# A macaron block on one core: the first q/k stack loaded from two DMA queues, and the second half's k and value projections interleaved with the first blocks of row maxima

### What does this kernel compute?

```python
x = x + 0.5 * ffn(layernorm(x))
x = x + attention(layernorm(x))
x = x + 0.5 * ffn(layernorm(x))
```

```python
qkv = x @ W_qkv_v.T @ W_qkv_u.T
scores = einsum('bhtd,bhsd->bhts', q, k) / sqrt(8)
y = softmax(scores) @ v
return y @ W_o_v.T @ W_o_u.T
```

### Which lines change?

Four things are different, all in the opening of the attention.

1. `load_stacks(0)` on SP becomes `load_first_stack`, called by SP for a = 0 and by ACT for a = 1, six DMAs each. ACT calls it behind `part1(3)` and before it normalises its tiles of the second half.
2. In it the six loads of q (three for each queue) wait only for the stores of q, and those of k for the stores of k, where all twelve waited for all stores.
3. PE projects 4 and 5 (q of the second half) before block 0 as before, and 6 and 7 (its k) behind blocks 0 and 1.
4. PE projects the values 2 and 3 behind blocks 2 and 3, not 8 and 9, into banks 4 and 5, not 6 and 7; it waits for ACT's part 0 of projections 4 and 5, not 6 and 7.

```diff
--- before.py
+++ after.py
@@ -366,9 +366,40 @@
         mpart_of = lambda c: mpart[:, 0:3 * MBLOCKS].rearrange("p (a c j) -> p a c j", a=2, c=3)[:, :, c, :]
 
 
-        v_bank = lambda i: bank[(2, 3, 6, 7)[i]]
+        v_bank = lambda i: bank[(2, 3, 4, 5)[i]]
         values_src = lambda i: v_bank(i).rearrange("p (c g h d) -> p g c h d", c=4, g=HEADS // GH, h=GH)
         values_dst = lambda i, g: v_all5[:, i // 2 * GH + g, 4 * (i % 2):4 * (i % 2) + 4, :, 0:HD]
+
+        def stack_rows(a, part):
+
+            first = HALF * a + HD * sum(Q_OF_K[:part])
+            return slice(first, first + HD * Q_OF_K[part])
+
+        def load_q(queue, g, a, part):
+
+            r, n = g % STACKS, Q_OF_K[part]
+            q = q_dram[0:n, (2 * g + a) * HD:(2 * g + a + 1) * HD, :]
+            queue.dma_start(q_stack[r][stack_rows(a, part), :, :, :].rearrange("p a l t -> p (a l t)"), q.rearrange("n d t -> d n t"))\
+                .then_inc(stack_loaded[r], 16)
+
+        def load_k(queue, g, a, part):
+
+            r, n = g % STACKS, Q_OF_K[part]
+            k = k_dram[part, (2 * g + a) * 2 * HD:(2 * g + a + 1) * 2 * HD, :].rearrange("(d l) t -> d (l t)", l=2)
+            queue.dma_start(k_stack[r][stack_rows(a, part), :, :].rearrange("p l t -> p (l t)"),
+                            k.unsqueeze(1).broadcast_to([HD, n, 2 * SEQ])).then_inc(stack_loaded[r], 16)
+
+        def load_first_stack(queue, a):
+
+            queue.wait_ge(stacks_cleared, 1)
+            for i in range(2):
+                queue.wait_ge(parts_stored[i], 16 * part_stores(i))
+            for part in range(len(Q_OF_K)):
+                load_q(queue, 0, a, part)
+            for i in range(2, 4):
+                queue.wait_ge(parts_stored[i], 16 * part_stores(i))
+            for part in range(len(Q_OF_K)):
+                load_k(queue, 0, a, part)
 
         block = ctx.enter_context(nc.Block())
 
@@ -439,18 +470,10 @@
 
                 def load_stacks(g):
 
-                    r = g % STACKS
                     for a in range(2):
-                        row = HALF * a
-                        for part, n in enumerate(Q_OF_K):
-                            rows = slice(row, row + n * HD)
-                            row += n * HD
-                            q = q_dram[0:n, (2 * g + a) * HD:(2 * g + a + 1) * HD, :]
-                            k = k_dram[part, (2 * g + a) * 2 * HD:(2 * g + a + 1) * 2 * HD, :].rearrange("(d l) t -> d (l t)", l=2)
-                            sp.dma_start(q_stack[r][rows, :, :, :].rearrange("p a l t -> p (a l t)"), q.rearrange("n d t -> d n t"))\
-                                .then_inc(stack_loaded[r], 16)
-                            sp.dma_start(k_stack[r][rows, :, :].rearrange("p l t -> p (l t)"),
-                                         k.unsqueeze(1).broadcast_to([HD, n, 2 * SEQ])).then_inc(stack_loaded[r], 16)
+                        for part in range(len(Q_OF_K)):
+                            load_q(sp, g, a, part)
+                            load_k(sp, g, a, part)
 
                 def load_m(u):
 
@@ -464,10 +487,7 @@
 
                 for i in range(4):
                     store_parts(i)
-                sp.wait_ge(stacks_cleared, 1)
-                for i in range(4):
-                    sp.wait_ge(parts_stored[i], 16 * part_stores(i))
-                load_stacks(0)
+                load_first_stack(sp, 0)
                 load_stacks(1)
                 for i in range(4, 8):
                     store_parts(i)
@@ -742,6 +762,7 @@
                     part0(i)
                     part1(i - 1)
                 part1(3)
+                load_first_stack(act, 1)
                 transposed(1, 2, 4)
                 for i in (4, 6):
                     part0(i)
@@ -1450,8 +1471,8 @@
                 project_v(0)
                 project_v(1)
                 sequence_rows(1)
-                for i in range(4, 8):
-                    project_qk(i)
+                project_qk(4)
+                project_qk(5)
                 pe.wait_ge(v_sb, 2)
 
                 def bank_free(kind, i):
@@ -1564,9 +1585,11 @@
                 for j in range(MBLOCKS):
                     for part in range(2):
                         max_scores(j, part)
-                    if j in (8, 9):
-                        pe.wait_ge(part0_sb, j - 1)
-                        project_v(j - 6)
+                    if j in (0, 1):
+                        project_qk(6 + j)
+                    if j in (2, 3):
+                        pe.wait_ge(part0_sb, 3 + j)
+                        project_v(j)
                 pe.wait_ge(v_act_sb, 2)
                 for j in range(MBLOCKS, MBLOCKS + AHEAD):
                     for part in range(2):
```

### What did one profiled run look like?

One profiled execution on the slowest core, in us unless ns is written; L12 is line 12 of the kernel. 1 busy time (PEld: TensorE's weight loads), 2 busy tenths in 40 slices (PEclk: granted clock), 3 DMA queues, 4 the chain that ended last, 5 costly groups with the idle time before them and its releaser, 6 DMA issues.

```text
span 633.2 us, 13827 instructions
## 1 busy us (share of the span) xinstructions
PE 549.9 (87%) x4594; PEld 218.0 (34%) x4594; DVE 463.5 (73%) x869; ACT 385.9 (61%) x831; POOL 148.1 (23%) x238
## 2 busy tenths in 40 slices
PE   3767999944789999999999999999999985799991
PEld 3435444422221222222222222222224444534541
DVE  5942444456578999999999999999996584534442
ACT  2501344313504999999999999999997742134440
POOL 2275344524500000000000000000000043215542
PEclk9986999987755999999999999999999997989996
DMA  8995222122331000101001010000000000111113
GB/s 270 352 363 162 76 86 86 47 73 101 121 127 50 2 3 1 52 3 50 4 5 49 2 53 3 2 2 3 2 2 2 3 26 27 33 39 55 52 39 143
DMA packets 39280, 40.70 MB, mean 64 GB/s; under 512 B 5193, under 2 KB 33502, under 8 KB 39216
## 3 DMA queue, kind: packets, MB, share of 16 engines
q1 hardware_dynamic: 36144, 35.58, 18.0%
q0 software_dynamic: 3072, 4.28, 2.0%
HBM read 26.85 MB, written 14.88 MB: 66 GB/s over the span
## 4 chain that ended last, share of the span: by engine, by line
PE 70%; DVE 12%; issue 5%; DMA 4%; ACT 4%; another core or an unknown queue 2%; POOL 1%; SPq 0%; POOLq 0%; ACTq 0%; DVEq 0%
PE bank L1505 22%; PE pair L1482 18%; PE pair L1366 8%; PE bank L1383 5%; DVE rowmax L1118 4%; PE pair L1375 3%; DMA xe<-rows 2%; ACT oT L791 2%; PE bank L1354 2%; PE bank L1494 1%; PE bank L1515 1%; PE bank L1274 1%; PE pair L1210 1%; PE bank L1434 1%
## 5 line engine op out<-in xcount | busy, mean ns | idle before, releaser
L1118 DVE TENSOR_REDUCE rowmax<-pair 128x1 f32<-128x1024 f32 x256 | 294.6, 1216 | 15.7 <-PE pair L1482 15.6
L778 ACT ACTIVATE arena<-bank 128x512 f32<-128x512 f32 x500 | 271.1, 597 | 30.8 <-PE bank L1494 23.6
L1482 PE MATMUL pair<-k_stack,q_stack 48*128 48x512 bf16 x512 | 162.7, 403 | 11.0 <-DVE rowmax L1118 9.9
L1505 PE MATMUL bank<-arena 128*32 128x256 f32 x2048 | 161.4, 393 | 3.1 <-ACT oT L791 0.7
L1494 PE MATMUL bank<-q_stack,k_stack 51*128 51x512 bf16 x500 | 152.2, 387 | 0.4 <-ACT arena L778 0.4
L1064 DVE TENSOR_TENSOR arena<-pair,arena 128x256 f32<-128x256 f32 x64 | 39.5, 617 | 73.5 <-ACT arena L685 59.2
L549 POOL DMA_INDIRECT y<-yb,slot_token x64 | 62.9, 983 | 88.3 <-ACT yb L690 69.6
L1505 PEld LDWEIGHTS bank<-arena 128*32 128x32 f32 x2048 | 43.4, 108 | 98.5 <-issue 63.5
L1366 PE MATMUL pair<-w_exp,xeT 128*64 x128 | 68.4, 617 | 0.8 <-ACT xeT L680 0.8
L1482 PEld LDWEIGHTS pair<-k_stack,q_stack 48*128 48x128 bf16 x512 | 28.4, 95 | 117.7 <-DVE rowmax L1118 83.7
L1368 PE MATMUL pair<-w_exp,xeT 128*64 128x512 f32 x128 | 68.4, 617 | 0.0
(11 more groups left out here) (197 smaller groups left out, 594.0 us busy)
## 6 DMA issues: line engine op xcount, KB each, us to landing
xe<-rows SPq DMA_DIRECT2D x64, 66.0 KB
w_exp<-in_r_gate SPq DMA_DIRECT2D x4, 1024.0 KB
w_exp<-in_r_up SPq DMA_DIRECT2D x4, 1024.0 KB
w_exp<-in_r_down SPq DMA_DIRECT2D x4, 1024.0 KB
rows<-q_stack SPq DMA_DIRECT2D x1, 2112.0 KB, 8.6
rows<-empty_row SPq DMA_DIRECT2D x32, 66.0 KB
q_stack<-y SPq DMA_DIRECT2D x8, 256.0 KB, 3.7
q_parts<-arena SPq DMA_DIRECT2D x12, 128.0 KB, 2.1
```

What stands on the lines that cost most here:

```text
L778: nc.scalar.activation(prob[c % 2 * GH + head_of(u, c, k)], ring_bank("score", STEPS * u + i), ACT.Exp, scale=SCALE).then_inc(prob_ready, 1)
L1118: nc.vector.tensor_reduce(rowmax[u % 2][:, m:m + 1], pair[j % 2][:, :], AX_X, ALU.max).then_inc(smax_read, 1)
L1482: ins = nc.tensor.matmul(pair[j % 2][:, part * BANK:(part + 1) * BANK], q_stack[r][rows, half, l, t * P:(t + 1) * P], k_stack[r][rows, l, ...
L1505: ins = nc.tensor.matmul(bank[6][32 * h:32 * (h + 1), cols], v_grp[u % 2][:, c, h, :], prob[c % 2 * GH + h][:, cols], start=(c == 0 and w ...
```

### What were the times without the change?

| what | value |
|---|---|
| time, median of 3 runs (lowest, highest) | 625.78 us (625.31, 625.93) |
| span of the profiled execution | 633.2 us |
| its mean granted TensorE clock | 0.927 |
| busy share of the span: PE, DVE, ACT, POOL | 87%, 73%, 61%, 23% |
| the opening of the attention, from the second half's statistics to the first scores | 153.8 to 198.5 us of the span |
| the units | 198.5 to about 475 us |

### Did it help?

Run time went down by 0.56%.

| | median (lowest to highest) | executions |
|---|---|---|
| before | 625.91 us (623.77 to 626.87) | 7 |
| changed | 622.26 us (619.77 to 623.53) | 7 |

The ratio is 0.9944, with a 95% interval of 0.9928 to 0.996: 3.65 us faster by the medians, 2.5 to 4.5 by the interval. The forecast was 4.3 us and 621.5.

A forecast was written before the change was run, and what follows sets the result against it. The prediction took DVE's chain of maxima in the attention's opening as the bound. Earlier start 1.8, plus stalls removed 3.5, less stalls added 1.0, made 4.3 us off the median 625.78: 621.5 us, range 620.2 to 624.6.

The forecast's parts named there:

- What bounds it: Opening of the attention: DVE's chain of maxima decides when scores start; the units behind it run at a fixed pace.
- Block 0 earlier: Block 0 takes the third projection's place on PE, so maximum 0 starts at 166.0, not 167.81: 1.8 us earlier.
- Stalls removed: Values 2 and 3 leave the places behind blocks 8 and 9: two DVE stalls of 1.74 go, 3.5 us less idle.
- Stalls added: Projections 6 and 7 and values 2 and 3 between blocks 0 to 4: 1.0 us more DVE idle at full clock.
- the prediction's sign: Sign 3: between maxima 0 and 4, four gaps of 0.2 to 0.3 us, and none of 1.74 us afterwards.
- Loads on two queues: Stack 0 loaded by SP and ACT, there by 162.4; worth nothing by itself, but needed for block 0 to move.
- ACT's issues: Six DMA issues ahead of ACT's `xn`, done at 158.3 to 159.4, in idle time: costed at nothing.
- rival A: ACT's issues take 1.2 us or more each, transposes start 2.4 us later: 1.9 us gained, 623.9; chance 0.14.
- Rival B: Transfers set stack 0's landing, so block 0 starts no earlier, near 167.2: 2.5 us gained, 623.3; chance 0.06.
- C: Clock full for the interleaved projections, half for values 2 and 3: 3.0 us given back, 624.5; chance 0.08.
- D: Clock at half through the whole interleaving, blocks 0 to 4: 6.7 us of stalls, 1.4 us slower, 627.2; chance 0.08.
- Rival E: Opening's gain lost behind it, by units at half clock or a second wait: 624.6 to 625.8; chance 0.06.

The follow-up runs named there:

- e4: Changed kernel, but projections 6 and 7 stay ahead of block 0 and values 2 and 3 stand behind blocks 2 and 3; 623.45 us, ratio 0.9969.
- e5: Changed kernel with the work between first blocks in halves: half a projection behind blocks 0 to 3, two products of values behind blocks 4 to 7; 620.12 us.
- e1: Kernel before with only the two queues and split waits for stack 0, PE's order as before; 625.62 us, ratio 1.0001.
- e2: Changed kernel's PE order alone, stack 0 loaded by SP behind all four stores, no DMA on ACT; 622.37 us, ratio 0.9951.
- e7: Changed kernel, but SP issues all twelve loads of stack 0 with split waits and ACT none; 622.10 us, ratio 0.9925.
- a1: The changed kernel run again, nothing altered; 622.75 us, ratio 0.9941 to the kernel before.
- e8: e2 run again, twelve more times; median 625.59 us, ratio 1.0014, seven at 623.0 to 626.3 and five at 628.6 to 631.9.
- e6: Changed kernel with half of projection 4 ahead of block 0, eleven halves behind blocks 0 to 10, first negated maxima loaded ahead of stack 2; 628.86 us, two groups.
- e10: e5 with ten unused projections added in PE's idle time ahead of the second half's transposes; 619.33 us, ratio 0.9887.

### Why was the prediction right, point by point?

**What bounds it.** Right. At the first scores PE was waiting for a maximum, and the units then ran on unchanged (427.6 us to the end, 427.7 before without ACT's wait).

**Block 0 earlier.** 1.8 us forecast, 8.18 - 6.42 = 1.76 measured, at the same low clock. But the forecast treated this as a gain beside the stalls of projections 6 and 7, and these eat most of it: e4, without the move, is only 0.5 us behind in its opening.

**Stalls removed.** 3.5 forecast, both gone.

**Stalls added: the term that was mis-sized.** The forecast took spacings of 1.34 and 1.46 us, 5.6 in all, 1.0 over DVE's own 4.6. The four took 6.43, so 1.8 over (1.5 as stalls in DVE's rows, the rest because a step without a stall is 1.15 and a maximum lasts 1.22); each stall was 0.36 to 0.40, where the prediction's sign was 0.2 to 0.3. I had halved what a block occupies at half clock (0.48; measured 0.53) and priced a projection by the streaming of its two halves (0.86; 1.06 measured) and a set of values by two in a row (0.98; 1.09 measured). e5 shows what was missing: a fixed 0.2 us for each piece that stands between two blocks, which pieces in a row do not pay. With the measured 1.8 the sum is 1.76 + 3.5 - 1.8 = 3.4, against 3.5 by the openings and 3.65 by the times.

**Loads on two queues.** That nothing on the path came from them directly holds (e1), and "without it block 0 could not move" was too strong: block 0 came 1.0 us later, not where it was before (e2), which is what the figure beside it, about 166 for 164.97, had said. What I hadn't seen is that the wait endangers the clock. And I counted on both queues, while the split of the waits alone does it (e7).

**ACT's issues, rival A.** 0.91 and 0.67 us an issue instead of SP's 0.62. They ended at 157.40, and `xn` could have started about 0.2 us earlier (158.79 was 0.2 us behind the start of `shift`, which is at 157.02 here). Nobody waited for it. The rival falls.

**Rival B and the Trainium skill's rule.** Stack 0 was there in time, so rival B falls. The rule of the Trainium skill (page "DMA: Bandwidth & Descriptors", section "Issuing engines are not separate DMA queues") that issuing from several engines saves little came out right in effect, e7 being as fast with one queue. Its reason did not: twelve issues still took 7.7 us, and were simply early enough.

**Rivals C and D, the clock.** In all three profiles at the changed kernel's places (changed, a1, e7) the clock was near full in the interleaving, and no time of 13 points to anything else. D's mechanism is real, with its place and its four steps (2.96 to 2.97 us measured for all four, so 2.96 was right for the values and 2.67 too low for the projections), but with whole pieces it was seen only behind a wait of 2 us (e2, e8). Thirteen times without it agree with 8%, but are too few to tell it from less. My argument for the low chance, that the two projections ahead had raised the clock before, is what e6 bears out from the other side: with half a projection ahead, it did not rise in the profiled one of the nine long executions.

**Rival E.** From the first scores on nothing was lost in the profiled execution (427.6 us for 427.7, and 426.3 in a1). That the openings (3.5 us) and the medians (3.65) agree to 0.2 us is partly luck: one execution's opening moves by 1.5 us with the clock, and only because it rose late in both profiles are they a fair pair. The pair with the early clock, e1 and a1, says 3.6.

**A remark that was wrong.** I had spread the 7.4 us between the span of before and its median "all over the program". It is one wait of ACT, 7.01 us long. Taking the gain off the median was right all the same.

### What carries over to other kernels?

Where one engine's chain sets a stage, work of the other kind goes between its steps only in pieces smaller than the slack of a step at the clock of that place, and each piece costs a fixed 0.2 us more (as measured here at the full clock): the eight pieces of e5 took no stall where four whole ones took 1.5 us. Price such a plan at both clocks, and look at more than the median: an order that was best in three executions (617) was the worst in nine (629). A load that is "hidden anyway" still has to land before PE would wait for it, if behind that wait stands work that only pays at the full clock; and before a second queue is added, see whether the first one waits for more than it needs.

### What did the runs show of the hardware that I had not expected?

- A busy PE does not by itself bring the full clock. With the transposes and at least two whole float32 projections in a row the clock had risen at the latest 6.3 us behind the start of the transposes in every profile (changed kernel: block 0 at 163.58 still takes 0.90 us, the projection behind it at 164.41 runs at the full clock, and 163.5 to 171.2 has 0.95). With halves of projections and 48-row blocks in turn PE was busy for 24.2 of 24.2 us at 0.50, and with whole projections, sets of values and blocks in turn for 12.69 of 12.70 us at 0.51. Such mixes also ran at the full clock, once it was there: 0.95 in the changed kernel, 0.99 over 12.9 us in the first profile of the blocks-first kernel, 1.00 over 13 us in e10. The Trainium skill, page "TensorE: Matmul & The Clock Gate", Part 1, "The HAM clock gate", says that the throttle follows how busy PE has recently been; by the busy time in these rows that does not hold, and the measurement decides.
- The same program's opening differed by 1.5 us between two executions (35.4 and 33.9) by when the clock rose, though the 13 times of that program stay within 0.4% of their median.
- A piece of float32 work between two bfloat16 blocks costs PE a fixed 0.2 us or so at the full clock, beside its products (1.09 us for four products of values, 0.65 for two).
- ACT needs 0.91 us for an issue of q's loads and 0.67 for k's, beside 0.69 and 0.65 on SP in the same stretch.
